# Order of the first value chunks, lots of dense-weight loads, and buffers of the output stage in an eight-core transformer layer

## The diff under test

Six edits. (1) TensorE takes value chunks 0 and 1 of blocks 0 and 1 after turning those, turns block 2, takes its chunks 0 and 1, then chunks 2 and 3 of the three blocks, then turns block 3 and takes its chunks 0 to 3; before, blocks 0 to 2 were turned first and three chunks stood between the turnings of block 3. The loads of `wv` start at the first half of block 2 instead of block 3. (2) `total` comes one step later for the units of the last key/value head. (3) The early dense loads are limited by the number of steps in a unit instead of being issued in one go. (4) Programs of 7 blocks have ten residual buffers instead of five, and (5) one more output buffer, so some waits for stores fall away. (6) The last block takes column 8 before column 7.

```diff
--- before.py
+++ after.py
@@ -88,7 +88,7 @@
         self.steps = self.tile0[NP]
         self.tstep = []
         for u in range(self.NU):
-            at = self.last(u) + 4
+            at = self.last(u) + (5 if u >= self.NU - NP else 4)
             self.tstep.append(max(at, self.tstep[-1] + 3) if self.tstep else at)
         self.early = [u + 2 < self.NU and self.tstep[u] + 2 > self.tile0[u + 2] for u in range(self.NU)]
         self.cstep = {}
@@ -148,7 +148,7 @@
             self.tseq += [(p, c) for c in self.tail for p in (NP - 2, NP - 1)]
         self.A1 = len(self.pre) * NP
         self.A2 = self.A1 + len(self.tseq)
-        self.dtail = [(p, c) for p in range(NP) for c in (7, 8)]
+        self.dtail = [(p, c) for p in range(NP) for c in ((7, 8) if p < NP - 1 else (8, 7))]
 
 
         self.loads = {}
@@ -365,8 +365,9 @@
             self.oqr = at("oqr", [128, 3, 832], F32, C0)
             C0 += 3 * 3328
             XQ = [204 * KB, C0, 57 * KB, 57 * KB + 1664, 57 * KB + 3328] if big else [
-                196 * KB, 198 * KB, 200 * KB, 202 * KB, 204 * KB]
-            self.x2q = [at(f"x2q{k}", [128, 832], BF16, XQ[k]) for k in range(5)]
+                196 * KB + 1664 * k for k in range(6)] + [186 * KB + 1664 * k for k in range(4)]
+            self.nx = len(XQ)
+            self.x2q = [at(f"x2q{k}", [128, 832], BF16, XQ[k]) for k in range(self.nx)]
             C0 += 1664 if big else 0
             assert C0 <= Y0, C0
 
@@ -376,6 +377,9 @@
                 spare = at(f"spare{p}", [128, 2, 832], F32, (61 * KB + 896 if big else 64 * KB) + (p - 1) * MAIN * 2) if p else None
                 self.oq.append([self.oqr[:, q, 0:OUTW[q]] if q < 3 else
                                 (spare[:, q - 3, 0:OUTW[q]] if p else self.oqr[:, q - 3, 0:OUTW[q]]) for q in range(5)])
+            if not big:
+                self.oq[0][3] = at("oqx", [128, 832], F32, C0)
+                assert C0 + 3328 <= Y0
             last = at("oqe", [128, 5, 832], F32, 0)
             self.oq[NP - 1] = [last[:, q, 0:OUTW[q]] for q in range(5)]
 
@@ -397,7 +401,7 @@
     s_own, s_xt, s_kv = sems("own_stored", 5), sems("xto_loaded", 3), sems("kv_loaded", 8)
     s_rg = sems("ring_loaded", 16)
     s_xr, s_x2st = sems("xres_loaded", 5), sems("x2_stored", 3)
-    s_b3, s_b367, s_x2q, s_out = sems("b3_loaded", 2), sem("b367_loaded"), sems("x2q_loaded", 5), sems("out_stored", 3)
+    s_b3, s_b367, s_x2q, s_out = sems("b3_loaded", 2), sem("b367_loaded"), sems("x2q_loaded", 10), sems("out_stored", 3)
     s_tr, s_te = sem("transposed"), sem("transposed_copied")
     s_acc, s_ev = sem("kv_accumulated"), sem("kv_evicted")
     s_sxp, s_sx, s_mn = sem("half_sums_done"), sem("sums_done"), sem("mean_spread")
@@ -490,17 +494,26 @@
                 mm.then_inc(s_acc, 1)
 
         t.wait_ge(s_const, 32)
-        for k in range(3):
+        for k in range(2):
             for q in range(4):
                 turn_x(k, q)
+        for c in range(2):
+            for k in range(2):
+                value_chunk(k, 0, c)
         for q in range(4):
-            if q < 3:
-                value_chunk(q, 0, 0)
+            turn_x(2, q)
+        for c in range(2):
+            value_chunk(2, 0, c)
+        for c in range(2, 4):
+            for k in range(3):
+                value_chunk(k, 0, c)
+        for q in range(4):
             turn_x(3, q)
-        value_chunk(3, 0, 0)
+        for c in range(4):
+            value_chunk(3, 0, c)
         for g in range(NG):
             if g == 0:
-                for c in range(1, 8):
+                for c in range(4, 8):
                     for k in range(4):
                         value_chunk(k, 0, c)
                 for c in range(8):
@@ -974,10 +987,10 @@
                     if q == 0:
                         s.wait_ge(s_oa, 9 * NP)
                 elif p == 0:
-                    if q >= 3:
+                    if q == 4 or (q == 3 and R.big):
                         s.wait_ge(s_out[q - 3], 16)
                 elif q < 3:
-                    s.wait_ge(s_out[q], 16 * (p + 1 if q < 2 else p))
+                    s.wait_ge(s_out[q], 16 * (p + 1 if q == 1 or (q == 0 and R.big) else p))
                 elif q == 3:
                     s.wait_ge(s_on, 5 * p)
                 src = M.y2[:, p, OUTO[q]:OUTO[q] + OUTW[q]] if q < 4 else M.y67[:, p % 2, :]
@@ -1214,7 +1227,7 @@
                 bias = M.b367[:, COLO[c] - MAIN:COLO[c] - MAIN + w]
                 if p == 0:
                     v.wait_ge(s_b367, 16)
-                if c == 7 and p >= 2:
+                if p >= 2:
                     v.wait_ge(s_on, 5 * (p - 1))
             v.wait_ge(s_oa, a + 1)
             v.tensor_tensor(dst, pp[:, (a + off) % 8, 0:w], bias, ALU.add).then_inc(s_oe, 1)
@@ -1230,15 +1243,15 @@
             for q in range(5):
                 o = 5 * p + q
                 v.wait_ge(s_on, o + 1)
-                v.wait_ge(s_x2q[q], 16 * (p + 1))
-                v.tensor_tensor(M.oq[p][q], M.oq[p][q], M.x2q[q][:, 0:OUTW[q]], ALU.add).then_inc(s_of, 1)
+                v.wait_ge(s_x2q[o % M.nx], 16 * (o // M.nx + 1))
+                v.tensor_tensor(M.oq[p][q], M.oq[p][q], M.x2q[o % M.nx][:, 0:OUTW[q]], ALU.add).then_inc(s_of, 1)
 
         for p in range(NP):
             k = FIRST + 2 * NP + p
-            evict_down(a, p, 7)
+            evict_down(a, p, R.dtail[2 * p][1])
             if p >= 1:
                 add_out(p - 1)
-            evict_down(a + 1, p, 8).then_inc(s_bst, 1)
+            evict_down(a + 1, p, R.dtail[2 * p + 1][1]).then_inc(s_bst, 1)
             a += 2
             if p >= 2:
                 v.wait_ge(s_on, 5 * (p - 1))
@@ -1288,9 +1301,11 @@
             while w_next < 4 * KVH and R.qdone[R.TQ * (w_next // 4 - 1) + R.TQ - 4 + w_next % 4] < R.last(u):
                 load_wq(w_next // 4, w_next % 4)
                 w_next += 1
-            while n_next < NR and R.qdone[R.NQ - 1] < R.last(u) and (R.big or n_next < 14):
+            room = 2 * (R.last(u) - 2 - max(R.qdone[R.NQ - 1], R.last(u - 1) + 3 if u else 0))
+            while n_next < NR and room > 0 and (R.big or n_next < 14):
                 load_dense(n_next)
                 n_next += 1
+                room -= 1
             split(u)
 
         def load_xres(k):
@@ -1437,7 +1452,7 @@
 
         def load_x2q(o):
             p, q = o // 5, o % 5
-            sy.dma_start(M.x2q[q][:, 0:OUTW[q]], X2DR[p][:, OUTO[q]:OUTO[q] + OUTW[q]]).then_inc(s_x2q[q], 16)
+            sy.dma_start(M.x2q[o % M.nx][:, 0:OUTW[q]], X2DR[p][:, OUTO[q]:OUTO[q] + OUTW[q]]).then_inc(s_x2q[o % M.nx], 16)
 
         sy.wait_ge(s_x4, R.NZ)
         for c in range(2):
@@ -1449,23 +1464,23 @@
             sy.wait_ge(s_oe, NP * (c - 1))
             sy.dma_start(M.b3s[:, c % 2, 0:COLW[c]], b3r[:, COLO[c]:COLO[c] + COLW[c]]).then_inc(s_b3[c % 2], 16)
         sy.wait_ge(s_oe, 7 * NP)
-        for o in (2, 3, 4):
+        for o in range(2, M.nx):
             load_x2q(o)
         for o in range(5 * NP):
             p, q = o // 5, o % 5
             sy.wait_ge(s_of, o + 1)
             if p == NP - 1:
                 done = s_end
-            elif q < 3 or p == 0:
+            elif q < 3 or (p == 0 and (q == 4 or R.big)):
                 done = s_out[q % 3]
             else:
                 done = s_fin
             sy.dma_start(yout[p][:, OUTO[q]:OUTO[q] + OUTW[q]], M.oq[p][q]).then_inc(done, 16)
-            if o + 5 < 5 * NP:
-                load_x2q(o + 5)
+            if o + M.nx < 5 * NP:
+                load_x2q(o + M.nx)
         for h in range(3):
-            sy.wait_ge(s_out[h], 16 * (NP if h < 2 else NP - 1))
-        sy.wait_ge(s_fin, 16 * 2 * (NP - 2))
+            sy.wait_ge(s_out[h], 16 * (NP if h == 1 or (h == 0 and R.big) else NP - 1))
+        sy.wait_ge(s_fin, 16 * (2 * (NP - 2) + (0 if R.big else 1)))
 
     roles = [Role(own) for own in OWN]
     mems = [Mem(R, f"_{r}") for r, R in enumerate(roles)]
@@ -1516,7 +1531,7 @@
         @block.gpsimd
         def _(g):
             place = g.snap(g.partition_id() & 3)
-            g.wait_ge(s_x[3][0], 16)
+            g.wait_ge(s_x[2][0], 16)
             for h in range(2):
                 for c in range(8):
                     g.dma_start(wv[:, h, 4 * c:4 * c + 4, :], wvd[h, c]).then_inc(s_wv[8 * h + c], 16)
```

## What the kernel has to compute

```python
# x: (2, 4096, 4096) f32; 32 query heads, 8 key/value heads, head size 128
def attn(q):                       # causal, grouped heads
    qs, ks, vs = split(q @ w_qkv.T, [4096, 5120])
    scores = einsum('bskgd,btkd->bkgst', qh, kh) / sqrt(128)
    probs = softmax(where(causal, scores, min))
    return einsum('bkgst,btkd->bskgd', probs, vh).reshape(B, S, 4096) @ w_dense.T
def ffn(x):                        # w12 (8192, 4096), w3 (4096, 4096)
    x1, x2 = split(x @ w12.T + b12, 2)
    return (silu(x1) * x2) @ w3.T + b3
x = x + layernorm(attn(layernorm(x)))
x = x + layernorm(ffn(layernorm(x)))
```

## The kernel as it stood

| what | value |
|---|---|
| time, median of 3 runs | 3544.29 us (3544.26 to 3544.54) |
| the profiled execution, time / span of its slowest core | 3544.43 us / 3542.2 us |
| spans of the other cores | 3495.4 to 3541.6 us |
| PE busy, core 3 | 3447.5 us, 97% of the span |
| VectorE / ScalarE / GpSimd busy, core 3 | 1568.2 / 1134.8 / 270.7 us |
| TensorE's wait for `slo` of `split` (L593), core 3 | 11.9 us in 5 waits |
| last matmul ends, core 3 / core 0 | about 3517.7 us / 3522.9 us |
| busy share of the DMA engines, 3480 to 3500 us, core 3 / core 0 | 1.00 / 0.99 |

### One profiled run, no edit

The page is one execution under the profiler, slowest core; times in us unless marked ns, Lnnn a source line. Parts: engine busy times, 40 slices in busy tenths (PEclk is TensorE's granted clock), DMA queues, the critical chain, the costliest instruction groups (busy, mean ns, idle before and its releaser), DMA issues.

```text
span 3542.2 us, 46969 instructions; the slowest of 8 cores (3495.4 to 3542.2 us)
## 1 busy us (share of the span) xinstructions
PE 3447.5 (97%) x17464; PEld 1694.9 (48%) x17464; DVE 1568.2 (44%) x1430; ACT 1134.8 (32%) x1317; POOL 270.7 (8%) x392
## 2 busy tenths in 40 slices
PE   5999999999999999999998999999999999999997
PEld 3444444444444444444443444655555555544454
DVE  3256666766078788878888000450000000011125
ACT  2122222222078778778877000230000000000004
POOL 1000000000001111111112101110000000000000
PEclk9999999999999999999999999999999999999998
DMA  9833232323622123222313545695454454454447
GB/s 216 187 117 110 79 106 78 115 90 101 184 51 53 41 57 63 48 46 57 65 27 66 98 77 108 120 174 109 84 95 83 84 95 82 85 114 89 81 87 239
DMA packets 126111, 342.05 MB, mean 97 GB/s; under 512 B 44080, under 2 KB 73392, under 8 KB 102576
## 3 DMA queue, kind: packets, MB, share of 16 engines
q0 software_dynamic: 39744, 191.91, 30.5%
q1 hardware_dynamic: 86128, 146.96, 13.1%
HBM read 484.57 MB, written 46.14 MB: 150 GB/s over the span
## 4 chain that ended last, share of the span: by engine, by line
PE 91%; DMA 4%; DVE 2%; ACT 2%; issue 1%; POOL 1%; SPq 0%; ACTq 0%; DVEq 0%; POOLq 0%
PE pp L708 21%; PE pp L475 12%; PE pp L460 11%; PE pp L619 11%; PE pp L532 11%; PE pp L720 9%; PE pp L582 3%; PE pp L567 3%; PE pp L584 3%; PE pp L565 3%; DMA xs<-xb 2%; DMA yout<-oqr 1%; DVE acc L1133 1%; DMA slabs<-wgd 1%; PE pp L487 1%
## 5 line engine op out<-in xcount | busy, mean ns | idle before, releaser
L708 PE MATMUL pp<-attn,slabs 128*128 128x512 bf16 (+1 forms) x4096 | 777.7, 353 | 5.8 <-DMA slabs<-wgd 5.8
L895 ACT ACTIVATE pex<-pp,bsb 128x1024 bf16<-128x1024 f32 (+1 forms) x632 | 680.3, 1085 | 168.2 <-PE pp L567 136.6
L1133 DVE TENSOR_TENSOR acc<-acc,pex 128x1024 f32<-128x1024 f32 x488 | 610.7, 1251 | 86.2 <-ACT pex L895 52.0
L708 PEld LDWEIGHTS pp<-attn,slabs 128*128 128x128 bf16 x4096 | 400.4, 98 | 379.2 <-issue 7.8
L532 PE MATMUL pp<-xto,wq 128*128 128x384 bf16 (+1 forms) x2048 | 488.1, 353 | 9.3 <-ACT q L870 8.4
L475 PE MATMUL pp<-xnt,wk 128*128 128x512 bf16 x2048 | 448.9, 379 | 0.0
L460 PE MATMUL pp<-wv,xnt 128*128 128x512 bf16 x1792 | 392.6, 379 | 0.0
L619 PE MATMUL pp<-ring,attn 128*128 128x512 bf16 (+1 forms) x2016 | 391.2, 355 | 1.0 <-ACT ytm L914 1.0
L720 PE MATMUL pp<-ring,x 128*128 128x512 bf16 (+1 forms) x2016 | 387.5, 355 | 0.0
L1168 DVE SCALAR_TENSOR_TENSOR x<-pp,bsb,silst 128x512 bf16<-128x512 f32 (+1 forms) x64 | 43.8, 684 | 712.8 <-PE pp L708 712.8
L475 PEld LDWEIGHTS pp<-xnt,wk 128*128 128x128 bf16 x2048 | 200.3, 98 | 234.0
(11 more groups left out here) (83 smaller groups left out, 2069.7 us busy)
## 6 DMA issues: line engine op xcount, KB each, us to landing
slabs<-wgd POOLq DMA_DIRECT2D x64, 1024.0 KB, 10.4
xt<-xbt SPq DMA_DIRECT2D x48, 1024.0 KB, 7.0
wq<-wqd POOLq DMA_DIRECT2D x32, 1024.0 KB, 8.4
ring<-wdd POOLq DMA_DIRECT2D x64, 512.0 KB, 6.9
ring<-w3d POOLq DMA_DIRECT2D x64, 512.0 KB, 5.9
xs<-xb SPq DMA_DIRECT2D x16, 1024.0 KB, 11.9
wv<-wvd POOLq DMA_DIRECT2D x16, 512.0 KB, 27.7
wk<-wkd POOLq DMA_DIRECT2D x8, 1024.0 KB, 62.8
```

The source lines that it names most:

```text
L708: mm = t.matmul(pp[:, bank, 0:w], M.slabs[:, slab, i, :], attn[:, i, tok], start=(i == 0), stop=(i == IC - 1))
L895: s.activation(M.pex[:, n % R.npex, 0:w], src[:, 0:w], AF.Exp, bias=bsb[:, SHIFT_COL:SHIFT_COL + 1]).then_inc(s_exp, 1)
L1133: v.tensor_tensor(both, both, ex.rearrange("p (a c) -> p a c", a=2), ALU.add).then_inc(s_add, 1)
```

## On the chip

About level: a run takes 0.21% less time than it did.

The changed kernel takes 3538.56 us (median of 16 runs) beside 3545.89 us for the kernel before (also 16 runs) in the same comparison. In some runs of every kernel one half of the cores, or all, were in a slower state, at a lower granted clock; the medians of the times count these runs, the ratios and the spans of the cores leave them out. The ratio is 0.9979 with a 95% interval of 0.9971 to 0.9987, so 7.4 us less of 3546, between 4.6 and 10.3. Predicted were 3537 us and 7 us less.

The account below looks back on a forecast made before the run. TensorE was taken to bound both slowest programs. Core 3 gains 5 + 11 + 5 = 21 us, core 0 5 + 2 = 7; cores 0 and 4 then set the end: 3544.3 - 7 = 3537 us, range 3529 to 3543.

Parts of the forecast that it names:

- The opening gives 5 us on all cores: Opening, common to all cores: value chunks fill part of about 12 us of TensorE waits; 5 us, between 1 and 9.
- Half rate in the gaps, and an idle TensorE around the turning of block 3: Opening: chunks in gaps run near 0.47 us each, twice the bulk's; block 3's turning stands alone, so not all returns.
- The sums: 2 us on core 0, 11 us on core 3: Attention loop: delayed sums and spaced dense loads can remove the wait for the split, 2.4 us and 11.9 us.
- The buffers give 5 us on core 3, the narrow column nothing on core 0: Output stage: further buffers return 5 of core 3's 24.5 us after the last matmul; narrow column last is neutral on core 0.
- The way to the other side: Opening: value weights arrive late for chunks ahead of block 3's turning, TensorE stalls, giving 3548 us; chance of slower 0.05.

Follow-up runs that it names:

- opening alone: Kernel before with only the new order of turnings and value chunks, and value weights started at block 2: 3539.26 us, ratio 0.9984.
- attention loop alone: Kernel before with only the last head's sums one step later and the early dense loads in lots: 3541.06 us, ratio 0.9990.
- output stage alone: Kernel before with only the last block's column order and the extra residual and output buffers of 7-block programs: 3544.17 us, ratio 1.0013.

## Looking back

### Why the prediction was right, and which of its steps were not

The prediction said 3537 us, 7 us less; measured were 3538.56 us and 7.4 us less (4.6 to 10.3). That the numbers agree so well is partly luck. The prediction let cores 0 and 4 set the end and gave them 5 us from the opening and 2 us from the attention loop; the traces show 1.3 and 1.4 us there. The spans of these two cores fell by 3.3 us, and 2.3 us more came from the cores that the sum left out.

**What the time is made of.** The metric is the slowest of eight cores, and four of them end close together, each a few us earlier or later from run to run. Over 26 runs of the kernel before, 12 of the changed kernel and 8 to 10 of each other kernel in the table, the medians of the later core of each pair are, in us:

| kernel | cores 0, 4 (9 blocks) | cores 3, 7 (7 blocks) | slowest of the four |
|---|---|---|---|
| before | 3539.8 | 3541.6 | 3542.1 |
| all edits | 3536.5 | 3528.8 | 3536.5 |
| opening alone | 3535.6 | 3536.5 | 3536.7 |
| attention loop alone | 3537.5 | 3535.1 | 3538.4 |
| output stage alone | 3541.3 | 3538.8 | 3542.3 |
| all edits, block 5 loaded before block 4 is stored | 3533.3 | 3529.0 | 3533.3 |

The cause of the outcome is in this table: both pairs of cores became faster, and one of them alone would not have given it. Cores 0 and 4 gained 3.3 us (3539.8 to 3536.5). Cores 3 and 7, the slowest in 18 of 26 runs before, gained 12.8 us and were the slowest in none of 12 afterwards: a pair that leaves the race takes its share of the bad draws with it. The recorded spans of the 26 runs give an estimate of each part. With 12.8 us taken off cores 3 and 7 alone the slowest has a median of 3539.8 us, with 3.3 us taken off cores 0 and 4 alone 3541.6, and with both 3536.5, which is what was measured. The prediction set the gain equal to that of core 0; it had one profile, in which all pairs looked level, and did not see this second part.

The row of all edits was measured in another session than the other rows. Its fall of 5.6 us in the spans lies within the 4.6 to 10.3 us of the comparison, and so does that of the opening alone, 5.4 us. That the edits of the attention loop and of the output stage add to the time gained by the opening is not shown by these times.

**"The opening gives 5 us on all cores"**: right in the gaps of the opening, wrong for the end of cores 0 and 4. Their key matmuls start at 103.7 us on average over the profiles of the changed kernel and of the opening edit alone, against 108.5 over three profiles with the old opening, 4.8 us earlier. Their query matmuls, where the stage of keys and values is over, start at 618.6 against 619.9, 1.3 us earlier. In between TensorE waits for the normalised rows of block 5: 3.6 us on average with the new opening (3.9, 2.8, 3.1 and 4.8) and 1.0 us with the old one (3.1, twice 1.5 and three times none). After the wait of 3.9 us on core 0 it also runs eight matmuls in 3.55 us instead of 1.89. The failed step is that a gain at the front would pass through the later loads: block 5 may be loaded only when the first values are stored, the last of those stores takes 40 us in busy DMA engines, and on cores 0 and 4 the 1 MB store of block 4 is issued ahead of the load. With the load put ahead of that store the turning of block 5 began 1.3 us earlier on both cores, the slow matmuls on core 0 were gone, and the query matmuls started at 616.2 and 616.9 us, 2.9 and 1.2 us earlier than in the changed kernel. On cores 3 and 7, which store no block 4, 3.9 us of the opening are left at the query start (949.8 against 953.7).

In the Trainium skill, page "DMA: Bandwidth & Descriptors", section "Queues, rings and completion order", each DMA engine consumes the descriptors of one ring in order and takes turns between the queue rows that it has work for. The runs agree with the first half as far as they go: in the changed kernel block 5's statistics start 11.2 and 10.5 us after its load is issued behind the store of block 4 (cores 0 and 4), and with the load in front 8.4 and 7.1 us after. In the kernel before, with the store in front as well, they started after 6.6 and 12.1 us, so what else is in flight counts as much as the order.

**"Half rate in the gaps, and an idle TensorE around the turning of block 3"**: only in part. Of the 48 value matmuls that now stand ahead of block 3's turning, 8 ran slow on core 0 (3.50 us), 8 on core 4 (3.47 us) and 16 on core 3 (6.55 us), and the last 32 took 7.07 us on each, the full rate. TensorE does stand idle around that turning, 2.4 us on core 0. That the estimate of 5 us came out near 4.8 is no proof of the half rate.

**"The sums: 2 us on core 0, 11 us on core 3"**: too high on both. From query start to the first dense matmul cores 0 and 4 took 2.5 us less, but a wait of 1.0 us had only moved behind that matmul; up to the last sum of exponentials they took 881.9 us against 883.3, 1.4 us less. The wait for the split fell from 2.4 to 1.7 us on core 0 and from 2.9 to 1.7 on core 4. Cores 3 and 7 took 6.0 and 7.1 us less up to the last sum, since on core 3 the wait for the split fell from 11.9 to 7.7 us and not to zero. The part that blocked GpSimd's queue is gone: before, 14 dense loads took 7.44 us ahead of a split, and now 12 are issued right behind one. TensorE's wait for that split fell from 4.4 to 0.6 us, while that for the next one rose from 1.2 to 3.0. The later sums and the limited loads were not run apart, so the share of each is open. The timeline of GpSimd on core 3, before:

```profile
1917.66 7.44 POOL L1283 DMA_DIRECT2D ring<-wdd  x14 [13.03 <-PE pp L532]
1924.98 0.74 POOL L1274 CAST shi<-acc 128x512 bf16<-128x512 f32 x1
```

and after:

```profile
1914.26 1.95 POOL L1289 TENSOR_TENSOR slo<-acc,shi 128x512 bf16<-128x512 f32 x1
1916.16 6.38 POOL L1296 DMA_DIRECT2D ring<-wdd  x12
...
1928.78 0.61 POOL L1287 CAST shi<-acc 128x512 bf16<-128x512 f32 x1 [6.25 <-DVE acc L1142]
```

What is left is the split itself, 0.61 to 1.61 us and 1.95 us at 128x512, in five waits.

**"The buffers give 5 us on core 3, the narrow column nothing on core 0"**: the first was too high, the second holds with the output edits alone. There the end follows the start of the last matmul by 22.8 and 21.2 us on cores 3 and 7 (24.9 and 24.1 before), 2 to 3 us less, and by 22.1 and 21.2 us on cores 0 and 4, no less than before; the time ratio was 1.0013 (0.9982 to 1.0043).

**The way to the other side**, late weights ahead of block 3's turning: TensorE does wait for `wv`, 2.7 us on core 0 and 4.5 on core 4. It is a real cost, but smaller than what the filled gaps return. With the new order and the weights started at block 3 it waited 2.2 and 5.0 us, and the kernel was 2.8 us faster, which is not clear of zero (0.9992, 0.9982 to 1.0002), beside 5.7 with the whole opening edit. With the early weights and the old order there was no gain (1.0002, 0.9992 to 1.0012). These two were run on another chip.

**What stays open.** With the opening alone cores 0 and 4 ended 4.2 us earlier in the median, while its profile shows them 1.3 us ahead on average at the query start; the rest is not located. Together with the other edits the same cores gained only 3.3 us, and the runs do not show whether that is noise. The end of cores 0 and 4 followed the start of their last matmul by 17 us in the changed kernel, by 19 and 20 in the kernel before, and by 21 to 22 with the output edits alone, where all four cores end together. Core 0 had 17.5 us with the opening alone as well, with no edit in the output stage. Whether the neighbours' transfers make the difference was not tried.

### What to carry to other kernels

Work pulled forward in an opening is worth only what the next load with a deadline lets through: follow the chain from the moved work to that load, with what it must wait for and what is queued in front of it, before counting the gain. When an edit moves a wait past the mark at which you measure, the stage looks faster than it is: here 2.5 us of gain were 1.4. Where several cores end level, the time is the maximum of several noisy spans, so look at each core's span over many runs; making the pair that is slowest most often clearly faster pays even if the other pair gains little. Loads issued on the queue of an engine that also computes can hold up its work: look whether they can stand right behind it, as here, where the wait behind such a lot fell from 4.4 to 0.6 us together with another edit.

### What the runs showed of the hardware

Issuing 14 loads on GpSimd kept that engine for 7.44 us, 0.53 us each, and 12 took 6.38 us. A 128 KB store issued at 104.6 us, while the DMA engines were fully busy with weights, landed 40 us later. After 3.9 us of waiting on core 0 TensorE's granted clock was 0.66 on average over the next 5 us, so it ran at 1.2 GHz for a part of them and at 2.4 for the rest, and eight matmuls of 128x512 took 3.55 us instead of 1.89; the wait cost 1.7 us more than its length. A wait of 3.1 us at the same place on core 4 of the kernel before was followed by eight in 3.62 us. After 2.8 us there on core 4 of the changed kernel the clock stayed at 1.00, and after 3.5 us on core 4 with the new order alone eight took 1.89 us, so the length of the wait alone does not decide it. Starting 8 MB of value weights 5 us earlier (24.0 instead of 29.2 us) lengthened the median transfer from 29.5 to 36.6 us and the longest from 49.3 to 57.9 on core 0: more was in flight at once. If the longest was the last one issued (at 40.2 us before, 33.9 after), it landed near 89.5 us before and 91.8 after, an estimate, so no sooner.
